# One core, graph layer, attention and routed experts: two expert tiles share a column pass for their left-over units, and VectorE's late steps of a turn in another order, with the inner norm by halves

### What does this kernel compute?

```python
def gnn(h):                       # b1 [512], W1 [128,512], W2 [512,128]
    agg = eps * h + einsum('bnm,bmd->bnd', adj, h)
    h = silu(rmsnorm(agg @ W1 + b1, rms_weight))
    return h @ W2 + b2

def ffn(x):                       # 4 query heads of 32, 2 key and value heads
    h = rmsnorm(x, ln1_w)
    ...                           # rotary q and k, causal attention, x = x + y @ wo.T
    flat = rmsnorm(x, ln2_w).reshape(-1, 128)
    probs = softmax(flat @ router_w.T)          # 8 experts
    tp, ti = top_k(probs, 2); tp = tp / sum(tp)
    for e in range(8):                          # w1[e], w3[e]: [341,128], w2[e]: [128,341]
        hh = silu(flat @ w1[e].T) * (flat @ w3[e].T)
        out = out + weight[:, e] * (hh @ w2[e].T)
    return x + out

x = x + gnn(layernorm(x))
x = x + ffn(layernorm(x))
```

### Which lines change?

Second stage. The up weights of an expert are laid out in 704 columns instead of 768: gate units 0 to 351 with up units 320 to 351 behind them (three chunks of 128), up units 0 to 255 (two chunks), and up units 256 to 319 (64 columns). The last 64 are multiplied for two tiles together, one tile into output partitions 0 to 63 and the other into 64 to 127. VectorE's product of a tile is in three pieces. Weights and token columns have four buffers instead of two, and the down product runs two tiles behind the up product instead of one.

First stage. VectorE takes the first-norm statistics of a group two turns ahead of its graph layer, late in the turn, and no longer in the middle of the turn before; `maxes_2` comes before `x1_first`; the statistics of the second norm are aggregated by halves, and GpSimd's power for them is in two instructions.

```diff
+WHOLE_UNITS = 128 * (HID // 128)
+SPLIT_UNIT = WHOLE_UNITS + 64
+UNITS = WHOLE_UNITS + 96
+UP_COLS = 2 * WHOLE_UNITS + 128 + 64
...
-            lag = {"Z": 1, "A": 0, "B": -1, "C": -2, "D": -3}
+            lag = {"Y": 2, "Z": 1, "A": 0, "B": -1, "C": -2, "D": -3}
...
             def rstd_2(b):
-                pool.wait_ge(S("var2_done"), b + 1)
                 pool.wait_ge(S("hn_done"), b)
-                pool.tensor_tensor(rstd2[:], var2[:, 1, :], minus_half[:], ALU.pow).then_inc(S("rstd2_done"), 1)
+                for half in range(2):
+                    of = slice(2 * half, 2 * half + 2)
+                    pool.wait_ge(S("var2_done"), 2 * b + half + 1)
+                    pool.tensor_tensor(rstd2[:, of], var2[:, 1, of], minus_half[:, of], ALU.pow
+                                       ).then_inc(S("rstd2_done"), 1)
...
-                            ("Z", stats_1), ("D", slots), ("D", gates), ("A", ms_out), ("C", yT_out), ("B", ropes_k),
...
-                            ("A", scale_hid_2), ("C", ranked), ("B", maxes_1), ("A", x1_first), ("B", maxes_2),
-                            ("A", x1_second), ("A", stats_2)],
+            middle = [("D", slots), ("D", gates), ("A", ms_out), ("C", yT_out), ("B", ropes_k),
+                      ("B", ropes_q), ("C", x2_out), ("A", scale_hid_0), ("B", q_sum), ("A", scale_hid_1), ("C", choose),
+                      ("A", scale_hid_2), ("C", ranked), ("B", maxes_1), ("B", maxes_2), ("A", x1_first), ("Y", stats_1_ahead),
+                      ("A", stats_2_first), ("A", x1_second), ("A", aggregates_2_first), ("A", stats_2_second),
+                      ("Y", aggregates_1_ahead)]
...
-                dve.tensor_tensor(hhT[:, u % 2, :], pb[2 + u % 2][:, 0:HID_WIDE], act_g[:, u % 2, :], ALU.mult
-                                  ).then_inc(S("hh_done"), 1)
+                dve.tensor_tensor(hhT[:, u % 2, 0:WHOLE_UNITS], pb[2 + u % 2][:, 0:WHOLE_UNITS], act_g[:, u % 2, 0:WHOLE_UNITS],
+                                  ALU.mult)
+                dve.tensor_tensor(hhT[64:96, u % 2, WHOLE_UNITS:], pb[u % 2][96:128, WHOLE_UNITS:HID_WIDE],
+                                  act_g[64:96, u % 2, WHOLE_UNITS:], ALU.mult).then_inc(S("whole_done"), 1)
+
+            def left_units(n, u):
+                side = slice(64 * (u % 2), 64 * (u % 2) + 64)
+                dve.wait_ge(S("left_psum"), n - u % 2 + 2)
+                dve.tensor_tensor(hhT[0:64, u % 2, WHOLE_UNITS:], pb[3][side, WHOLE_UNITS:HID_WIDE],
+                                  act_g[0:64, u % 2, WHOLE_UNITS:], ALU.mult).then_inc(S("hh_done"), 1)
...
-                for c in range(HID_CHUNKS):
-                    last = pe.matmul(pb[2 + u % 2][:, cols(c)], w13[:, u % 2, cols(HID_CHUNKS + c)], tokT[:, u % 2, :], start=True, stop=True)
+                for c in range(2):
+                    last = pe.matmul(pb[2 + u % 2][:, cols(c)], weights[:, cols(HID_CHUNKS + c)], tokens, start=True, stop=True)
                 last.then_inc(S("u_psum"), 1)
 
+            def left_over(u):
+                for side in range(2):
+                    of = (u - 1 + side) % 4
+                    last = pe.matmul(pb[3][64 * side:64 * side + 64, WHOLE_UNITS:HID_WIDE], w13[of][:, UP_COLS - 64:],
+                                     tokT[:, of, :], start=True, stop=True)
+                last.then_inc(S("left_psum"), 2)
...
                     up(n, u)
-                    if not (isinstance(n, int) and n == TILES - 1):
-                        token_turn(n + 1, (u + 1) % UNROLL, i + (u + 1) // UNROLL)
...
-                    if since(n, 1):
-                        down(n - 1, u + 1, experts[u])
+                    if u % 2:
+                        left_over(u)
+                    if not (isinstance(n, int) and n >= TILES - 2):
+                        token_turn(n + 2, (u + 2) % UNROLL, i + (u + 2) // UNROLL)
+                    experts.append(expert_of(n))
+                    if since(n, 2):
+                        down(n - 2, u, experts[u])
```

More of the change, by code:

```diff
@@ L111, in gnn_attention_moe @@
         wk = sb("wk", [128, 2, KV_HEADS, HEAD_DIM])
-        w13e = sb("w13e", [128, EXPERTS, 2 * HID_WIDE])
+        w13e = sb("w13e", [128, EXPERTS, UP_COLS])
         w2e = sb("w2e", [128, EXPERTS, HID_CHUNKS, DIM])
@@ L206, in gnn_attention_moe @@
             "p (t n) -> p t n", t=2)
-        w13 = hid[:].rearrange("p c n -> p (c n)")[:, 0:4 * HID_WIDE].rearrange("p (u n) -> p u n", u=2)
+        w13_more = sb("w13_more", [128, 2, UP_COLS])
+        w13 = [hid[:].rearrange("p c n -> p (c n)")[:, UP_COLS * n:UP_COLS * (n + 1)] for n in range(2)]
+        w13 += [w13_more[:, n, :] for n in range(2)]
         expert_out = rope_q[:].rearrange("p r n -> p (r n)").rearrange("p (u c) -> p u c", u=UNROLL)
@@ L212, in gnn_attention_moe @@
         list_pads = sb("list_pads", [128, LISTS, ROW])
-        tokT = sb("tokT", [128, 2, 128])
+        tokT = sb("tokT", [128, 4, 128])
         expert_space = probsT[:].rearrange("p h n -> p (h n)")
@@ L260, in turn @@
                         step(*groups.values())
-            for i in range(-1, 4):
+            for i in range(-2, 4):
                 if once and i in once:
@@ L264, in pipelined @@
                 turn(i, True, first_steps if first_steps and i == 0 else steps)
-            with eng.Fori(4, GROUPS - 1) as i:
+            with eng.Fori(4, GROUPS - 2) as i:
                 turn(i, False)
-            turn(GROUPS - 1, True)
+            for i in range(GROUPS - 2, GROUPS):
+                turn(i, True)
             for i in range(GROUPS, GROUPS + 3):
@@ L448, in rstd_2 @@
             def rstd_2(b):
-                pool.wait_ge(S("var2_done"), b + 1)
                 pool.wait_ge(S("hn_done"), b)
-                pool.tensor_tensor(rstd2[:], var2[:, 1, :], minus_half[:], ALU.pow).then_inc(S("rstd2_done"), 1)
+                for half in range(2):
[3 more added lines that the diff above has]
+                                       ).then_inc(S("rstd2_done"), 1)
             def ratio_2(b):
                 pool.wait_ge(S("ln_var2_done"), b + 1)
-                pool.wait_ge(S("rstd2_done"), b + 1)
+                pool.wait_ge(S("rstd2_done"), 2 * b + 2)
                 pool.wait_ge(S("ln2_done"), b)
@@ L686, in weights @@
                 expert = act.value_load(tile_expert[0:1, bass.ds(n, 1)], min_val=0, max_val=EXPERTS - 1)
-                if since(n, 2):
-                    act.wait_ge(S("u_psum"), n - 1)
-                act.activation(w13[:, u % 2, :], w13e[:, bass.ds(expert, 1), :].rearrange("p e n -> p (e n)"),
+                if since(n, 4):
+                    act.wait_ge(S("left_psum"), n - u % 2 - 2)
+                act.activation(w13[u % 4], w13e[:, bass.ds(expert, 1), :].rearrange("p e n -> p (e n)"),
                                ACT.Copy, scale=norm2[:, 0:1]).then_inc(S("weights_done"), 1)
@@ L693, in columns @@
                 act.wait_ge(S("tokT_psum"), n + 1)
-                if since(n, 2):
-                    act.wait_ge(S("u_psum"), n - 1)
-                act.copy(tokT[:, u % 2, :], pa[u % 2][:, 0:128]).then_inc(S("tokT_done"), 1)
+                if since(n, 4):
+                    act.wait_ge(S("left_psum"), n - u % 2 - 2)
+                act.copy(tokT[:, u % 4, :], pa[u % 2][:, 0:128]).then_inc(S("tokT_done"), 1)
             def expert(n, u):
-                if not (isinstance(n, int) and n == TILES - 1):
-                    weights(n + 1, u + 1)
+                more = not (isinstance(n, int) and n >= TILES - 2)
+                if more:
+                    weights(n + 2, u + 2)
                 act.wait_ge(S("g_psum"), n + 1)
@@ L704, in expert @@
                 act.activation(act_g[:, u % 2, :], pb[u % 2][:, 0:HID_WIDE], ACT.Silu).then_inc(S("g_done"), 1)
[L705 to L708, removed]
+                if more:
+                    columns(n + 2, u + 2)
+            for n in range(2):
+                weights(n, n)
+                columns(n, n)
             tiles(act, expert)
@@ L770, in stats_1, with aggregates_1 @@
                 last.then_inc(S("stats1_done"), 1)
+            def aggregates_1(z):
                 dve.wait_ge(S("stats1_done"), z + 1)
@@ L776, in stats_1, with stats_1_now, stats_1_ahead, aggregates_1_ahead @@
                 last.then_inc(S("mv1_done"), 1)
+            def stats_1_now(z):
+                stats_1(z)
+                aggregates_1(z)
+            def stats_1_ahead(z):
+                if not (isinstance(z, int) and z == 1):
+                    stats_1(z)
+            def aggregates_1_ahead(z):
+                if not (isinstance(z, int) and z == 1):
+                    aggregates_1(z)
             def gram_product(a):
@@ L812, in x1_half, with x1_first, x1_second, stats_2 @@
                 dve.tensor_tensor(x1, pa[half][:, 0:COLS // 2], x1, ALU.add).then_inc(S("x1_done"), 1)
+            def x1_first(a):
+                x1_half(a, 0)
+            def x1_second(a):
+                x1_half(a, 1)
```

(100 more changed lines are left out.)

### What did one profiled run look like?

The page is one execution under the profiler, slowest core; times in us unless marked ns, Lnnn a source line. Parts: engine busy times, 40 slices in busy tenths (PEclk is TensorE's granted clock), DMA queues, the critical chain, the costliest instruction groups (busy, mean ns, idle before and its releaser), DMA issues.

```text
span 1401.3 us, 43820 instructions
## 1 busy us (share of the span) xinstructions
PE 1312.5 (94%) x11300; PEld 1091.6 (78%) x11301; DVE 924.8 (66%) x3178; ACT 1091.6 (78%) x2955; POOL 1006.3 (72%) x1146
## 2 busy tenths in 40 slices
PE   6999999999999999999998299999999999999996
PEld 4676666666666666666675199999999999999996
DVE  4788888888888888888888334444444444444443
ACT  2698989898989898989897277777777777777774
POOL 2368787877777777777876757777777677777776
PEclk9999999999999999999999599999999999999998
DMA  2721111111111111121201244444444544444443
GB/s 103 239 57 65 49 64 49 64 49 64 49 62 51 64 49 64 49 66 48 66 33 38 69 64 63 62 61 64 62 61 64 75 65 61 62 63 61 61 63 38
DMA packets 124177, 89.83 MB, mean 64 GB/s; under 512 B 17264, under 2 KB 111088, under 8 KB 123888
## 3 DMA queue, kind: packets, MB, share of 16 engines
q0 software_dynamic: 47072, 35.03, 18.2%
q1 hardware_dynamic: 76208, 53.23, 13.0%
q10 hardware_dynamic: 864, 1.19, 0.2%
HBM read 41.75 MB, written 47.64 MB: 64 GB/s over the span
## 4 chain that ended last, share of the span: by engine, by line
PE 45%; POOL 30%; issue 14%; DVE 7%; ACT 2%; DVEq 1%; DMA 1%; POOLq 0%; ACTq 0%; SPq 0%
POOL sorted L505 15%; PE pb L1311 13%; PE pb L1316 12%; PE pa L1324 6%; PE pb L1324 6%; POOL rstd L451 2%; PE pa L1333 2%; POOL rstd L421 2%; POOL rrms L428 2%; POOL ln_rstd L460 2%; POOL adj_eps L407 2%; PE pa L1181 2%; DVE stats L769 2%; DVE agg_gram L781 1%; POOL minus_mean L459 1%
## 5 line engine op out<-in xcount | busy, mean ns | idle before, releaser
L530 POOL DMA_INDIRECT out<-rope_q,token x270 | 420.1, 1556 | 167.5 <-issue 126.0
L689 ACT ACTIVATE hid<-w13e,attention_pack 128x768 f32 x270 | 252.5, 935 | 139.3 <-issue 134.4
L1056 DVE TENSOR_TENSOR probsT<-pb,probsT 128x384 f32<-128x384 f32 x270 | 150.6, 558 | 287.3 <-ACT probsT L704 274.0
L505 POOL DMA_INDIRECT sorted<-rows,slot x248 | 241.7, 975 | 84.8 <-issue 82.5
L1311 PE MATMUL pb<-tokT,hid 128*128 128x128 f32 x1620 | 229.7, 278 | 1.1 <-ACT tokT L696 1.0
L1316 PE MATMUL pb<-tokT,hid 128*128 128x128 f32 x1620 | 225.8, 276 | 0.0
L1311 PEld LDWEIGHTS pb<-tokT,hid 128*128 128x128 f32 x1620 | 203.6, 193 | 6.1 <-issue 1.9
L1316 PEld LDWEIGHTS pb<-tokT,hid 128*128 128x128 f32 x1620 | 203.5, 193 | 0.0
L601 ACT ACTIVATE probs<-pb,neg_max 128x128 f32<-128x128 f32 x512 | 182.3, 406 | 0.4
L1181 PE MATMUL pa<-gnn_pack,hid 128*128 128x128 f32 x1024 | 122.8, 278 | 8.3 <-ACT hid L575 8.3
L1181 PEld LDWEIGHTS pa<-gnn_pack,hid 128*128 128x128 f32 x1024 | 116.7, 192 | 17.2 <-ACT hid L575 17.2
(11 more groups left out here) (206 smaller groups left out, 2666.2 us busy)
## 6 DMA issues: line engine op xcount, KB each, us to landing
probs<-sorted SPq DMA_DIRECT2D x270, 66.0 KB, 2.0
xs<-in_x SPq DMA_DIRECT2D x32, 256.0 KB, 2.6
adj_in<-in_adj SPq DMA_DIRECT2D x32, 256.0 KB
out<-xs SPq DMA_DIRECT2D x32, 256.0 KB, 2.2
out<-rope_q,token POOLq DMA_INDIRECT x270, 3.3
sorted<-rows,slot POOLq DMA_INDIRECT x248, 2.3
w13e<-in_w13e SPq DMA_DIRECT2D x1, 3072.0 KB, 14.2
out<-zero_rows SPq DMA_DIRECT2D x1, 2048.0 KB, 23.0
```

Of the source, the lines that this page charges most:

```text
L505: pool.indirect_dma_start(t["sorted"][:], bass.IndirectOffsetOnAxis(ap=slot_of(d)[:, n, k:k + 1], axis=0), rows_of(d)[:, n, :], None).then ...
L530: pool.indirect_dma_start(t["out"][:], bass.IndirectOffsetOnAxis(ap=token[:, u:u + 1], axis=0), expert_out[:, u, :], None, compute_op=ALU. ...
L689: act.activation(w13[:, u % 2, :], w13e[:, bass.ds(expert, 1), :].rearrange("p e n -> p (e n)"), ACT.Copy, scale=norm2[:, 0:1]).then_inc(S ...
L1056: dve.tensor_tensor(hhT[:, u % 2, :], pb[2 + u % 2][:, 0:HID_WIDE], act_g[:, u % 2, :], ALU.mult).then_inc(S("hh_done"), 1)
```

### How long did it take before?

| | before |
|---|---|
| time, median of 3 runs | 1403.28 us |
| the profiled execution's own time | 1403.08 us |
| its span | 1401.3 us |
| granted TensorE clock, mean | 0.981 |
| PE busy (matmuls) | 1312.5 us, 94% |
| ACT (ScalarE) busy | 1091.6 us, 78% |
| POOL (GpSimd) busy | 1006.3 us, 72% |
| DVE (VectorE) busy | 924.8 us, 66% |
| chain that ended last, by engine | PE 45%, POOL 30%, issue 14%, DVE 7% |

### What did the forecast say?

The prediction took TensorE to bound the second stage and to have little idle time in the first; 1403 us less 22 (second stage) and 14 (first stage) gave 1367 us, range 1348 to 1388.

### What happened to the run time?

The edit cost 0.55% of the run time.

The changed kernel takes 1410.72 us (median of 5 runs, 1410.33 to 1411.89), the kernel before 1403.28 us (5 runs in the same comparison). The ratio is 1.0055, with a 95% interval of 1.0043 to 1.0066: slower by about 7.5 us. The profiled executions have spans of 1401.3 us before and 1410.1 us after, 8.8 us apart.

What follows compares the result with a forecast made beforehand.

Steps and rivals of the forecast that it cites:

- 22 us less from the second stage: Second stage: 0.06 to 0.10 us less a tile, 0.08 likeliest, over 270 tiles.
- TensorE sets the tiles: Second stage: TensorE bounds it at 2.13 us a tile, 19 passes of 0.112 us; ScalarE just follows.
- GpSimd's "issue" time: Second stage: most of GpSimd's 0.59 us idle is called issue; if it can't shrink, it takes the gain.
- four half-width passes take 0.25 to 0.33 us for two tiles: Second stage, left-over up units: half-width passes overlap and replace four whole passes of 0.45 us.
- 0.034 us a pass in the attention product: First-stage values product: four 32-column groups overlap, 128 passes in 4.3 us; taken as evidence that half-width passes overlap.
- the first stage gives 14 us, 0.45 us a turn: First stage: VectorE's reordering and earlier GpSimd powers shorten turns of some 23.3 us, over 31 turns.
- TensorE's wait for the inner norm: First-stage turn: TensorE waits 0.4 us a turn, 1.7 us in four turns, counted towards the gain.
- The strongest way to the other side: Both stages: no overlap, GpSimd's 2.1 us a tile stay, turns 0.15 us longer: 1408 us; chance of slower 0.06.

### Why was the prediction wrong?

The forecast was 1367 us, 22 us less from the second stage and 14 from the first. Measured were 1410.7 us, above the range. The main cause: in the second stage the narrow group takes 0.517 us for two tiles, where 0.25 to 0.33 us were expected and the whole passes that it replaces took 0.447. The change of TensorE to the 64-column shape and back adds 0.24 us around the group. With whole passes put back in its place and all else kept the kernel took 1402.0 us, 8.7 us less. The second cause is a deeper pipeline, which brought a new standstill of TensorE, worth 8.1 us, and a longer end.

**That TensorE sets the tiles: right.** A regular tile of before takes 2.119 us, 19 passes of 0.1115. In the changed kernel ScalarE's weights are ready some 3 us before they are used, and GpSimd waits for VectorE. Neither took the gain. GpSimd's "issue" time could shrink: before the additions it was 20.8 us in 100 us and is now 10.8.

**That four half-width passes take 0.25 to 0.33 us for two tiles: this step failed.** They take 0.517 us, more than the 0.447 us of the four whole passes they replace. That the two tiles run side by side was right: their passes start 7 ns apart, and with the narrow group done twice four more passes cost 0.222 us. What was missing were the borders. Going into the 64-column shape costs 93 ns more than one whole pass behind another, the way out 91, and the pass behind it 54. Without these 238 ns the group would take 0.279 us, inside the expected range. The estimate rested on 0.034 us a pass in the attention product, a group of 32 passes; busy time leaves out the gaps at a group's ends, which 32 passes share and four do not. The kernel before shows these gaps too: from its last attention pass to the next instruction are 203 ns, and 165 to the one behind. By the traces whole passes save 0.036 us in each of 270 tiles, 9.8 us, against 8.7 in the measured times; the standstill, told next, was longer in that run.

**What the prediction left out: the down product two tiles behind.** It gave something. In the kernel before two tiles of eight, where the loop starts its next turn, take 2.24 and 2.22 us, and their token columns are ready only 0.1 to 0.3 us before they are used; in the changed one columns are ready 2.1 to 2.6 us ahead and these gaps are gone. The kernel with whole passes, with 19 a tile as before, takes 2.121 us a tile against 2.149, 7.4 us in 270 tiles. That the early columns close the gaps is argued from the traces, not tested alone. It took more. The load of a tile's rows waits for a scaling that now comes one tile later, and its rows are wanted one tile earlier. Once, in the middle of the tiles, SyncE's loads pause for some 11 us behind eight padding stores. That pause was nearly bridged before: the longest tile there took 3.26 us. Now TensorE stands still for 4.7 us and then runs some 5 us at half clock, and the tile takes 8.77 us. The narrow passes have no part in it: with whole passes and the deeper pipeline it takes 9.46 us, with only the first-stage part of the change 2.97. With the padding stores spread over earlier loads the kernel took 1402.7 us, 8.1 us less. And the end, behind the start of the last tile, is 3.4 us longer, as the trace shows.

**That the first stage gives 14 us, 0.45 us a turn: this step failed too; the direction held, in part by luck.** With that part alone the kernel took 1398.4 us, 4.3 us less than the kernel before, and a regular turn fell from 23.276 to 23.249 us, by 0.03. Only 0.8 us of the gain come from 30 such turns; 2.4 us were made before the second group's graph output, which the prediction did not count. It counted TensorE's wait for the inner norm, 0.4 us a turn (0.34 in the mean of ten turns), as time to be had. VectorE filled its idle time and TensorE's wait fell by two thirds, but the one before the attention product grew from 1.6 to 2.6 us in ten turns. That product needs the last probabilities copied out by ScalarE and by VectorE, and in nine of ten turns both copies end within 0.1 us of each other; which one holds it is not shown. With 0.68 us a turn taken off ScalarE in the changed kernel the turn fell by 0.12 us more, and the wait for the inner norm came back. Two paths of nearly one length run side by side: shortening one buys only the difference. The norm by halves also has a price, as GpSimd's two powers take 0.72 and 0.68 us where the one took 1.04.

**The strongest way to the other side** was given as 1408 us, with half-width matmuls that don't overlap, a GpSimd that holds the tiles, and a first stage slower by 0.15 us a turn. The time was nearly that, by luck: the half-width matmuls do overlap, GpSimd had room, and the first stage became faster.

The sums of the single parts are near the whole: -2.4 us in the first stage, +9.8 for the narrow shape, -7.4 for the loop-end gaps, about +7 of standstill and +3.4 at the end are about +10, against 8.8 between the spans. Whole passes and spread stores together were not run; that their gains add is open. So is which of ScalarE's steps sets the turn of 23.26 us, and where in the first turns the 2.4 us were made.

### What carries over to other kernels?

A narrow group in the middle of whole-width matmuls has to pay for two changes of shape, here 0.24 us in all, and 0.05 us more between its first two rounds. Four narrow passes that replace four whole ones don't earn that back. With the narrow matmuls of each pair done twice, eight narrow passes took 0.517 + 0.222 = 0.739 us; eight whole ones would take 0.89, an estimate from 0.112 a pass. So a longer group, here one for four tiles, could gain; that was not run. Count the distances between starts before and behind an existing narrow group, not its busy time. When a step is moved one place back in a pipeline, look at every buffer that it frees later, and find the longest pause that these buffers bridge, even one that occurs once. A wait that TensorE shows on one path is worth its length only if the next wait in the turn doesn't grow in its place: look at what the in-order engine waits for right behind it.

### What did the runs show of the hardware?

- Two 64-column matmuls on different output partitions start 7 ns apart, and in a group that was made longer an additional round of two tiles costs 0.111 us, as one whole pass. The change of shape costs 93 ns going in and 91 going out, and the pass behind the way out comes 54 ns late. From the last pass of a group's first round to its second round are 153 ns, to each later round 103. For the 32-column group of the first stage the way out is 203 ns too.
- These gaps are in no row of the matmuls as idle time: the rows of the narrow group show 0.0, since the modelled ends of passes (298 ns in the mean) cover them. Only the weight load behind the group shows a part, 0.16 us. Distances between starts show them in full.
- Behind a wait of 4.7 us the granted clock was 0.50 for about 5 us of work, so the standstill cost 6.4 us more than a regular 2.4 us tile, and the next tile took 3.2 us.
